# A two-layer graph kernel on TensorE and VectorE: row norms from x (W G), the adjacency mask on GpSimd, four attention pieces a period instead of six

### What does this kernel compute?

```python
Xp  = einsum('bnf,fo->bno', x, W_a)
A   = einsum('bno,bmo->bnm', Xp, Xp)
mag = norm(A, axis=2, keepdims=True)
A   = A / (mag * swapaxes(mag, 1, 2))
e   = where(A >= 0, A, -0.2 * A)
att = softmax(where(adj > 0, e, -9e15), axis=2)
h   = elu(einsum('bnm,bmf->bnf', att, x) + bias)
x1  = layernorm(x + h)
out = layernorm(x1 + einsum('bnm,bmo->bno', adj, einsum('bni,io->bno', x1, weight)) + bias1)
```

### Which lines change?

Three things change. The row norms are taken as the sum over o of `(x (W G))[n,o] Xp[n,o]`: `W_a` is transposed once, `wg = W_a G` is one matmul in each batch, and `Xp G` comes from the transposed x that is there already, so that Xp is no longer transposed for it and ScalarE makes one 128x128 copy instead of two of 128x512. The mask of each adjacency tile is computed by GpSimd, in place in the buffer that the DMA filled; so that buffer comes free only after VectorE's maximum. TensorE's steady period has its attention in pieces of 18 and 14 chunks (steps 0 and 1) and 16 and 16 (steps 4 and 5), none at steps 2 and 6. Besides, VectorE takes the second half of the norm squares ahead of the layer statistics at step 4, and at the end one projection is put ahead of the last attention.

```diff
@@ uses @@
-            uses["e"].extend((("xT", k, 0), ("xp", k, 0), ("gram", k, 0), ("xpT", k, 0), ("y", k, 0), ("y", k, 1)))
+            uses["e"].extend((("xT", k, 0), ("xp", k, 0), ("gram", k, 0), ("wg", k, 0), ("y", k, 0), ("y", k, 1)))
...
-            uses["u"].append(("xpT", k, 1))
@@ sync @@
-                        sp.wait_ge(mask_ready, k + 1)
+                        sp.wait_ge(negv_ready, k + 1)
                         load_nat(k + NAT)
@@ tensor @@
-            def prep_xpT(j, g):
-                dst, full = open_bank(("xpT", j, g))
-                taken(("xp", j, g))
-                for t in range(HT):
-                    mm = pe.transpose(dst[:, t * P:(t + 1) * P], xp[:, g * HT + t, :], ident[:])
-                mm.then_inc(full, 1)
+            def prep_wT():
+                dst, full = open_bank(("wT", 0, 0))
+                pe.transpose(dst[:, 0:P], wa_sb[:], ident[:]).then_inc(full, 1)
+
+            def prep_wg(j):
+                dst, full = open_bank(("wg", j, 0))
+
+                taken(("wT", 0, 0))
+                taken(("gram", j, 0))
+                pe.matmul(dst[:, 0:F], w_t[:], gram[:], start=True, stop=True).then_inc(full, 1)
 
             def prep_y(j, g):
                 dst, full = open_bank(("y", j, g))
 
-                taken(("gram", j, 0))
-                taken(("xpT", j, g))
+                taken(("wg", j, 0))
                 for t in range(HT):
-                    mm = pe.matmul(dst[:, t * F:(t + 1) * F], xp_t[:, g * HT + t, :], gram[:], start=True, stop=True)
+                    mm = pe.matmul(dst[:, t * F:(t + 1) * F], xp_t[:, g * HT + t, :], wg[:], start=True, stop=True)
                 mm.then_inc(full, 1)
@@ tensor, steady period @@
-                        attend(j - 1, 1, 0, 12)
+                        attend(j - 1, 1, 0, 18)
                         if nxt:
                             prep_xp(j + 1, 0)
                     if i == 1:
                         if nxt:
                             prep_xp(j + 1, 1)
-                        attend(j - 1, 1, 12, 18)
+                        attend(j - 1, 1, 18, C)
...
                     if i == 2:
-                        attend(j - 1, 1, 18, C)
-                        if nxt:
-                            prep_xpT(j + 1, 0)
-                            prep_xpT(j + 1, 1)
+                        if nxt:
+                            prep_wg(j + 1)
...
-                        attend(j, 0, 0, 12)
+                        attend(j, 0, 0, 16)
                         if last and nxt:
                             project(j - 2, 1)
                     if i == 5:
-                        attend(j, 0, 12, 26)
+                        attend(j, 0, 16, C)
...
                     if i == 6:
                         aggregate(j - 1, 0, HT, T)
-                        attend(j, 0, 26, C)
...
+            project(B - 2, 0)
             attend(B - 1, 1, 0, C)
-            for half in range(2):
-                project(B - 2, half)
+            project(B - 2, 1)
@@ gpsimd @@
+            def row_mask(k):
+
+                pool.wait_ge(nat_in[k % NAT], (k // NAT + 1) * 16)
+                if k > 1:
+                    pool.wait_ge(negv_ready, k)
+                nc.gpsimd.tensor_scalar(adj_nat[:, k % NAT], adj_nat[:, k % NAT], 0.0, MASKED, ALU.is_le, ALU.mult
+                                        ).then_inc(mask_ready, 1)
+
+            row_mask(0)
             for g in range(2):
                 inverse_norm(0, g)
+            row_mask(1)
 
             for j in range(B):
                 last, old, nxt = j > 1, j > 0, j + 1 < B
                 for i in range(T):
+                    if 2 <= j * T + i + 1 < B * T:
+                        row_mask(j * T + i + 1)
@@ vector @@
-            def row_mask(j, i):
-                k = j * T + i
-                dve.wait_ge(nat_in[k % NAT], (k // NAT + 1) * 16)
+            def mask_and_max(j, i):
+                k = j * T + i
+                dve.wait_ge(leaky_ready, k + 1)
+
+                dve.wait_ge(mask_ready, k + 1)
                 if k >= 2:
 
                     dve.wait_ge(pt_ready, k - 1)
-                nc.vector.tensor_scalar(masked[:, i % 2], adj_nat[:, k % NAT], 0.0, MASKED, ALU.is_le, ALU.mult
-                                        ).then_inc(mask_ready, 1)
-
-            def mask_and_max(j, i):
-                dve.wait_ge(leaky_ready, j * T + i + 1)
-                dve.wait_ge(mask_ready, j * T + i + 1)
-                nc.vector.tensor_tensor_reduce(masked[:, i % 2], score[:, kept(i)], masked[:, i % 2],
+                nc.vector.tensor_tensor_reduce(masked[:, i % 2], score[:, kept(i)], adj_nat[:, k % NAT],
                                                -1.0, TOP, ALU.add, ALU.min, neg_max[:, j % 2, i:i + 1]
                                                ).then_inc(negv_ready, 1)
...
                     if i == 4:
+                        if nxt:
+                            norm_squares(j + 1, 1)
                         statistics(h, 0, j - 1, 1)
-                        if nxt:
-                            norm_squares(j + 1, 1)
```

More of the change, by code:

```diff
@@ L54, in gnn_kernel @@
     uses = {b: [] for b in ("e", "u", "h0", "h1", "h2", "h3", "s0", "s1")}
-    for b, item in (("e", ("xT", 0, 0)), ("u", ("xT", 0, 1)), ("h0", ("xp", 0, 0)), ("h1", ("xp", 0, 1)), ("h2", ("gram", 0, 0)),
-                    ("e", ("xpT", 0, 0)), ("u", ("xpT", 0, 1)), ("h0", ("y", 0, 0)), ("h1", ("y", 0, 1)),
+    for b, item in (("e", ("xT", 0, 0)), ("u", ("xT", 0, 1)), ("h0", ("xp", 0, 0)), ("h1", ("xp", 0, 1)), ("h3", ("wT", 0, 0)),
+                    ("h2", ("gram", 0, 0)), ("e", ("wg", 0, 0)), ("h0", ("y", 0, 0)), ("h1", ("y", 0, 1)),
                     ("h2", ("xsT", 0, 0)), ("h3", ("xsT", 0, 1))):
@@ L62, in gnn_kernel @@
         if k == 1:
-            uses["e"].extend((("xT", k, 0), ("xp", k, 0), ("gram", k, 0), ("xpT", k, 0), ("y", k, 0), ("xsT", k, 0)))
-            uses["u"].extend((("xT", k, 1), ("xp", k, 1), ("xpT", k, 1), ("y", k, 1), ("xsT", k, 1)))
+            uses["e"].extend((("xT", k, 0), ("xp", k, 0), ("gram", k, 0), ("wg", k, 0), ("y", k, 0), ("xsT", k, 0)))
+            uses["u"].extend((("xT", k, 1), ("xp", k, 1), ("y", k, 1), ("xsT", k, 1)))
             continue
         if k < B:
-            uses["e"].extend((("xT", k, 0), ("xp", k, 0), ("gram", k, 0), ("xpT", k, 0), ("y", k, 0), ("y", k, 1)))
+            uses["e"].extend((("xT", k, 0), ("xp", k, 0), ("gram", k, 0), ("wg", k, 0), ("y", k, 0), ("y", k, 1)))
             uses["u"].extend((("xT", k, 1), ("xp", k, 1)))
@@ L120, in gnn_kernel @@
         gram = sb("gram", [P, F])
+        w_t = sb("w_t", [F, F])
+        wg = sb("wg", [P, F])
         xs_hi = sb("xs_hi", [P, 2, N], F32R)
@@ L436, in _ @@
             pe.wait_ge(wa_in, 16)
+            prep_wT()
             for g in range(2):
                 prep_xp(0, g)
-            prep_xpT(0, 0)
             prep_gram(0)
-            prep_xpT(0, 1)
+            prep_wg(0)
             for g in range(2):
@@ L457, in _ @@
                 if i == 3:
-                    prep_xpT(1, 0)
-                    prep_xpT(1, 1)
+                    prep_wg(1)
                 if i == 4:
@@ L538, in take @@
                 src = bank[b]
-                if item[0] == "gram":
+                if item[0] in ("gram", "wT", "wg"):
                     src = src[:, 0:F]
@@ L549, in take_xp @@
                 take(("xp", j, g), xp[:, g * HT:(g + 1) * HT, :])
-            def take_xpT(j, g):
-                take(("xpT", j, g), xp_t[:, g * HT:(g + 1) * HT, :])
             def scale_xp(j, g):
@@ L605, in _ @@
             take_xT(0, 0)
+            take(("wT", 0, 0), w_t[:])
             take_xp(0, 0)
-            take_xpT(0, 0)
             take(("gram", 0, 0), gram[:])
+            take(("wg", 0, 0), wg[:])
             scale_xp(0, 0)
@@ L628, in _ @@
                 if i == 3:
-                    take_xpT(1, 0)
-                    take_xpT(1, 1)
+                    take(("wg", 1, 0), wg[:])
                 if i in (5, 6):
@@ L644, in _ @@
                         take(("gram", j + 1, 0), gram[:])
-                    if i == 3 and nxt:
-                        take_xpT(j + 1, 1)
                     if i in (6, 7) and nxt:
@@ L649, in _ @@
                     leaky(j, i)
+                    if i == 2 and nxt:
+                        take(("wg", j + 1, 0), wg[:])
                     if i == 0:
@@ L663, in _ @@
                         normalise(x1, h, 0, j - 1, 0, x1_ready)
-                    if i == 2 and nxt:
-                        take_xpT(j + 1, 0)
                     if i in (4, 5) and nxt:
@@ L884, in _ @@
             take(("xp", 0, 1), xp[:, HT:T, :])
-            take(("xpT", 0, 1), xp_t[:, HT:T, :])
             for g in range(2):
                 norm_squares(0, g)
-            row_mask(0, 0)
             dve.wait_ge(rmag_ready, 2)
@@ L897, in _ @@
             for i in range(T):
-                if i == 0:
-                    row_mask(0, 1)
```

(14 more changed lines are left out.)

### What did one profiled run look like?

How to read it: one execution, slowest core, us unless ns; L and a number is a source line. 1 busy time by engine, 2 the same in 40 slices (tenths; PEclk the granted TensorE clock), 3 DMA queues, 4 the chain that set the end, 5 groups by cost and what they waited for, 6 DMA issues and landing times.

```text
span 447.2 us, 13669 instructions
## 1 busy us (share of the span) xinstructions
PE 412.2 (92%) x5632; PEld 326.5 (73%) x5632; DVE 381.0 (85%) x857; ACT 254.4 (57%) x416; POOL 105.3 (24%) x161
## 2 busy tenths in 40 slices
PE   8698799999999999899998999999998999887992
PEld 8597698867977598676987679775987758474841
DVE  1579898988899988998899988999789979998833
ACT  2286556565547656486655656466664854457242
POOL 0201010320112610333112700135103421026162
PEclk9799999999999999999999999999999999999998
DMA  6969349998797679997899959998699557992311
GB/s 184 240 192 258 106 139 256 235 238 209 205 248 215 190 221 252 234 230 198 201 242 229 248 163 256 244 224 196 182 251 229 188 168 193 246 223 63 95 47 47
DMA packets 90749, 89.24 MB, mean 200 GB/s; under 512 B 8256, under 2 KB 82496, under 8 KB 90688
## 3 DMA queue, kind: packets, MB, share of 16 engines
q1 hardware_dynamic: 89712, 87.92, 79.8%
q10 hardware_dynamic: 976, 0.46, 0.5%
HBM read 84.15 MB, written 4.19 MB: 198 GB/s over the span
## 4 chain that ended last, share of the span: by engine, by line
PE 66%; DVE 24%; issue 5%; ACT 4%; POOL 1%; DVEq 0%; POOLq 0%
PE h_ps L394 19%; PE bank_u L408 16%; DVE masked L786 5%; DVE p_t L796 5%; DVE adj_t L807 4%; PE s_ps L364 4%; PE s_ps L370 3%; PE s_ps L371 3%; PE s_ps L374 3%; PE bank_e L318 3%; ACT score L571 3%; PE bank_e L408 2%; DVE xp_t L819 2%; PE bank_e L345 2%; PE bank_e L309 1%
## 5 line engine op out<-in xcount | busy, mean ns | idle before, releaser
L575 ACT ACTIVATE masked<-masked,neg_max 128x1024 f32<-128x1024 f32 x64 | 73.6, 1149 | 72.0 <-DVE neg_max L786 72.0
L786 DVE CUSTOM_DVE_ANT_0 masked<-score,masked 128x1024 f32<-128x1024 f32 x64 | 78.2, 1222 | 29.0 <-ACT score L571 28.4
L408 PE MATMUL bank_u<-adj_t,x 128*128 128x512 f32 x224 | 99.9, 593 | 0.4 <-DVE z L870 0.4
L394 PE MATMUL h_ps<-x_rep,p_t 32*128 32x129 f32 x3072 | 98.2, 274 | 1.8 <-issue 1.8
L394 PEld LDWEIGHTS h_ps<-x_rep,p_t 32*128 32x128 f32 x3072 | 90.7, 187 | 11.2 <-issue 10.5
L571 ACT ACTIVATE score<-s_ps 128x1024 f32<-128x1024 f32 x64 | 65.4, 1022 | 56.2 <-PE s_ps L374 41.4
L807 DVE STREAM_TRANSPOSE adj_t<-adj_quad 128x1024 f32<-128x1024 f32 x64 | 78.3, 1231 | 0.2
L796 DVE STREAM_TRANSPOSE p_t<-masked 128x1024 f32<-128x1024 f32 x64 | 77.7, 1214 | 0.7
L408 PEld LDWEIGHTS bank_u<-adj_t,x 128*128 128x128 f32 x224 | 40.9, 190 | 44.1 <-issue 43.0
L714 POOL TENSOR_SCALAR var_eps<-mv 128x4 f32<-128x4 f32 x32 | 10.0, 311 | 200.4 <-DVE mv L837 200.1
L708 POOL TENSOR_TENSOR rmag<-magsq,neg_half 128x4 f32<-128x4 f32 x16 | 19.6, 1255 | 127.8 <-DVE magsq L819 127.8
(11 more groups left out here) (98 smaller groups left out, 534.3 us busy)
## 6 DMA issues: line engine op xcount, KB each, us to landing
adj_nat<-in_adj_dram SPq DMA_DIRECT2D x64, 512.0 KB, 6.3
adj_quad<-in_adj_dram SPq DMA_DIRECT2D x256, 128.0 KB, 4.0
x_rep<-in_x_dram SPq DMA_DIRECT2D x96, 128.0 KB, 4.6
x_nat<-in_x_dram SPq DMA_DIRECT2D x30, 128.0 KB, 3.7
out_dram<-z SPq DMA_DIRECT2D x56, 64.0 KB, 2.0
out_dram<-x1b SPq DMA_DIRECT2D x6, 64.0 KB, 1.8
x_nat<-in_x_dram ACTq DMA_DIRECT2D x2, 128.0 KB, 3.4
b_sb<-in_L_gnn_bias_dram SPq DMA_DIRECT2D x2, 64.0 KB, 5.5
```

Of the source, the lines that this page charges most:

```text
L394: mm = pe.matmul(h_ps[:, a, 0:F + 1], p_t[group, half, (a + s) % Q * T + t, :], rows_x, start=(c == 0), stop=(c == C - 1))
L408: mm = pe.matmul(dst[:], x1[:, m, :], adj_t[:, (j * 2 + half) % RING, m, :], start=(m == 0), stop=(m == T - 1))
L575: nc.scalar.activation(masked[:, i % 2], masked[:, i % 2], ACT.Exp, scale=-1.0, bias=neg_max[:, j % 2, i:i + 1]).then_inc(exp_ready, 1)
L786: nc.vector.tensor_tensor_reduce(masked[:, i % 2], score[:, kept(i)], masked[:, i % 2], -1.0, TOP, ALU.add, ALU.min, neg_max[:, j % 2, i:i ...
```

### How fast was the old version?

| | |
|---|---|
| median of 3 runs | 456.27 us (453.18 to 456.6) |
| the profiled execution | 449.02 us, its span 447.2 us |
| PE busy | 412.2 us, 92% |
| DVE busy | 381.0 us, 85% |
| ACT busy | 254.4 us, 57% |
| POOL busy | 105.3 us, 24% |
| DMA | 89.24 MB, mean 200 GB/s |
| chain that ended last | PE 66%, DVE 24%, issue 5%, ACT 4%, POOL 1% |

### What was predicted before the run?

TensorE was taken as the bound. Per period, 1.1 us of transposes plus 1.5 us of waits less 1.0 us idle: net 1.6, 10 us over six; plus 3 us for first period and end, less 2: 445 us, range 437 to 454.

### Did it help?

Change in run time: +10.9%.

The changed kernel takes 501.12 us (median, 496.63 to 502.82) against 454.73 us for the kernel before beside it: 1.109 times the time, with an interval of 1.102 to 1.116. It is slower by 46 us. The profiled execution's span is 497.9 us.

A forecast was written before the change was run, and what follows sets the result against it.

The forecast's parts named there:

- TensorE is the bound.: Steady period: TensorE busy 52.15 of 54.00 us, VectorE 49.70, so most of what leaves VectorE would not shorten the time.
- GpSimd needs perhaps 1.2 to 2.4 us for a mask, and it should be hidden.: Each adjacency mask on GpSimd: estimated from its two-input addition, 2376 ns, and expected to hold up no maximum.
- some 6.7 us: Time between one VectorE maximum, after which GpSimd's mask begins, and the next maximum, which wants that mask.
- a gain of 3 us: First period, where VectorE is nearer the bound, and the end: together perhaps 3 us saved.
- About 1.0 us of new idle: Step 2, left with only scores and one small matmul: TensorE's next scores wait for ScalarE's 1.02 us pass.
- 1.1 us a period: TensorE, steady period: eight Xp transposes go, 1.18 us, less about 0.1 us for one new matmul.
- 1.5 us: TensorE's waits for VectorE before attention and projection: lighter VectorE and new step 4 order save some 1.5 us a period.
- 1.6 us a period, 10 us in six: Net steady-period gain from transposes and shorter waits, less step 2's new idle; 10 us over six periods.
- The strongest other side, 468 us by a slow mask or a late reload.: Rival: adjacency reload released a step later, or slow GpSimd mask, delays each maximum; 468 us; slower by over 1% at 0.09.
- 0.4 us a step on 64 steps: The rival's delay of each maximum by a late reload or slow mask, said to more than eat the gain.

### Why was the prediction wrong?

The forecast was 445 us (437 to 454) from 456; the change measured 501 us. The main cause: a mask takes GpSimd 3.67 us and not 2.4 at most, and the attention work that was taken out of steps 2 and 6 had been filling time that VectorE sets. The two lose by about equal amounts: with the mask alone given back to VectorE the changed kernel takes 475.6 us, 25.5 us less; with the six attention pieces put back as well it takes 456.8 us, 18.8 us less again. In the other order the steps are 20.4 and 23.9 us, so the two add. The third part, norms by x (W G), left the kernel 0.5 to 1.4% above the one before, and level with it (450.6 against 451.9 us) once one copy was moved.

**"TensorE is the bound."** That is true of the kernel before as a share: TensorE is busy 97% of a steady stretch (52.15 of 54.00 us; a period is 51.9 us, a little less than that stretch). The step that failed was to take from it that only TensorE's own work counts. It is so busy because the order of its work hides the chain score, slope, maximum, exponential, transpose and attention of every step. All three parts leave its work nearly as it was or smaller (busy 412 us before, 423 us after, the latter partly at half the clock) and lengthen that chain or uncover it. One stretch shows it best: from the scores of step 2 to the first attention of step 4 VectorE's work takes 14.33 us in the kernel before, and 14.34 us with 14 attention chunks taken out of it as well as with the eight transposes alone gone. What TensorE is spared inside it comes back as a wait.

**"GpSimd needs perhaps 1.2 to 2.4 us for a mask, and it should be hidden."** A mask took 3.67 us, half above the bound. I had bounded it by GpSimd's addition of the same size (2.38 us, two inputs), as if inputs set the time; this one has one input and two arithmetic steps. The Trainium skill, GPSIMD Engine Reference, Engine selection, says of one-input operations there that they run "roughly line-rate"; this one did not, at 5.5 times VectorE's 0.66 us for the same operation, and the measurement decides.

And it was not hidden. The slack of "some 6.7 us" is an average step. At the start of the first batch, where TensorE has no attention between the scores, maxima follow each other every 2.7 to 4.3 us with VectorE's mask, and a mask that waits for the maximum before made that 5.15 us, or 8.1 us where a norm chain stood in GpSimd's order too. By the eighth maximum the changed kernel was 10.8 us behind the same kernel with VectorE's mask (62.44 against 51.61 us), about half of the 22.6 us between the two traces; the forecast had this first period as part of a gain of 3 us. With the wait between maximum and mask taken away the kernel took 490.3 us, 10.8 us less.

The rest, some 12 to 15 us in the steady periods and the end, is put down to GpSimd's being occupied, and its division is open. Two things are seen. GpSimd's order puts its addition of the bias under a maximum, which then takes 3.27 us for 1.22: seven times, 14.0 us of VectorE's time; the residual operations under masks add 7.2 us. So VectorE was rid of 42.4 us of masks, and all its operations together grew shorter by only 21 us. And the norm chains queue behind the masks. With VectorE's own mask, and the same work done idly on GpSimd, the kernel took 489.8 us, 14.2 us more than without, and ScalarE waited 24 us longer for those chains; but in the change itself these waits of ScalarE were only 2 us longer, so this run proves a danger and does not measure the share. Moving only the bias addition out of the way, which would tell, was not tried.

**"About 1.0 us of new idle" for the empty step 2.** The mechanism was right and the term too small by a factor of four: in a period TensorE waited 0.9 us for ScalarE's pass, 1.0 us for the norm squares and 2.6 us for p_t at step 4, 4.5 us together, and came out of the last at 1.2 GHz for several microseconds, so that 64 matmuls of 2.07 us took 3.82 us. The 14 chunks that stood at step 2 did not only cover the pass of that step. They were 3.3 us of the 14.3 us that VectorE needs for steps 2 and 3, which carry the division by the sum, the norm squares and the residual, and that TensorE had to stand through without them. A period grew from 51.9 us to 55.0 us and more. With these chunks alone put back, and the other half still in two pieces, the kernel took 459.2 instead of 475.6 us.

**"1.1 us a period" for the transposes, and "1.5 us" for TensorE's waits.** The first was mis-sized: TensorE reaches the scores of step 3 only 0.6 us earlier (5.04 us after those of step 2, where it took 5.64 us), and these 0.6 us come back whole as a longer wait for p_t at step 4 (1.47 us for 0.86 us). Besides, a new wait came: the copy of wg stands ahead of an exponential in ScalarE's order and, with step 2 filled, waits 2.7 us for its matmul, which made the stretch to step 4 15.5 us and TensorE's waits for p_t 17.6 us in all, where they had been 9.0. The copy put behind the exponential took 6.3 us off and brought them to 12.2 us. Of the 1.5 us, the wait for the norm squares, 1.0 us a period, did go with their new place in VectorE's order, and the other did not. The whole is a gain of 0 to 0.9%, not the 1.6 us a period, 10 us in six, that I had added up.

**The strongest other side, 468 us by a slow mask or a late reload.** A slow mask was the right mechanism with too small a price and too small a chance (0.09 for slower by over 1%); it alone makes about half of the loss. (Its 0.4 us a step on 64 steps are 25.6 us, which on 445 us would have given 471 us.) The late reload was not it: with the buffer still released after the maximum but the mask on VectorE, VectorE's waits for adjacency rows were 2.2 us in all. The earlier release was never put back by itself, so a small share of it, through other transfers, isn't excluded.

### What carries over to other kernels?

A saturated engine's order of work is part of what keeps it saturated: before a piece is moved, add up the other engines' work that it covers, over all the steps until the next consumer, not only the one wait beside it. Work given to an idle engine is priced by its own duration there, by what else stands in that engine's queue, and by what it stops on the engine it was taken from, also by pushing older work there under an operation that it stops; a lighter busy sum on the latter shows none of these. An average step hides the short ones: look for the stage with the least time between two uses. A new small instruction on an in-order engine belongs behind what is ready earlier.

### What did the runs show of the hardware?

VectorE's maximum, with two inputs in SBUF, stood still while GpSimd's addition read: seven maxima beside x1b took 3.27 us for 1.22 us. Its transposes, with one input, kept their 1.20 to 1.25 us under any mask, 67 of them wholly under one. This agrees with the Trainium skill, SBUF — State Buffer, Who interferes with whom, which has a VectorE instruction with two SBUF inputs contend with a GpSimd instruction that reads SBUF, the one that comes second being blocked whole. Under GpSimd's masks, which read SBUF too, it doesn't come out like that: the residual's second operation (L862) averaged 1,005 ns for 692 ns and never took over 1.41 us, and with the masks running ahead, of 30 maxima wholly under a mask of 3.6 us 18 took the usual 1.18 to 1.23 us and 12 took 1.46 to 2.07 us. None was blocked for the rest of the mask, and the measurement decides.

With waits of 0.89, 1.01 and 2.58 us between steps 2 and 4 (mask on VectorE, four pieces) TensorE's granted clock was 0.50 (1.2 GHz) after the last, and 1.00 again by 256 us; in all six steady periods of that kernel the 64 matmuls behind the 2.58 us wait took 3.25 to 3.82 us for 2.07. With the 2.58 us wait alone (mask on VectorE, six pieces) three of six periods ran them in 2.07 us and three in 3.00 to 3.49 us. In the kernel before, with a wait of 0.9 us there and one of 1.0 us behind it, they took 2.07 us each time.
